# Layer norm with its rows kept on chip and split over three engines, routing interleaved with the first retention slots

### What does this kernel compute?

```python
xn = layernorm(x)                                   # no scale or shift
# retention: 16 heads of 8 features, rotated Q and K, per-head decay, group norm
Q, K, V = xn @ WQ.T, xn @ WK.T, xn @ WV.T           # per head
R = ((rot(Q) @ rot(K).T) * decay) @ V
s = group_norm(R, gamma, beta) @ WO
# mixture: 8 experts, 2 chosen for each token
logits = xn @ gate_w.T + gate_b
top_w, sel = top_k(logits, 2);  rw = softmax(top_w)
h = gelu(xn @ w1[e] + b1[e]);   y = h @ w2[e] + b2[e]   # 128 -> 512 -> 128
g = silu(sum over the two choices of rw * y)
out = x + s * g
```

### What was edited?

Normalised rows stay in SBUF, each with room for its destination, its two weights and the mark of its second expert; transposes stay in SBUF too, in the buffer that later takes the retention's output. Of each four tiles ScalarE normalises two and GpSimd two; VectorE keeps the moments. Eight input buffers are loaded ahead instead of four, the first before the tables. The gate weights are padded with zeros to 128 columns. The first half of the choosing and two filling slots stand within the layer norm; ranking and routing move to GpSimd, with the copies out of PSUM on ScalarE. The sends read the kept rows, so no rows come back from DRAM. The expert weights are loaded once routing is done. Each expert tile finds from its own number which of a row's two choices it serves.

```diff
-            def ln_load(n, b):
-                eng.dma_start(x4[:, b], by_tile(x)[:, ds(n * LG, LG), :]).then_inc(sem(f"x_in{b}"), 16)
+            def ln_load(n):
+                b = n % XB
+                if n >= XB:
+                    eng.wait_ge(sem("normalised"), n - XB + 1)
+                    eng.wait_ge(sem("late_normalised"), n - XB + 1)
+                eng.dma_start(x4[:, b], by_tile(x)[:, n * LG:(n + 1) * LG, :]).then_inc(sem(f"x_in{b}"), 16)
...
             for q in range(QPS):
-                turned_in(q)
-            rows_in(0, 0)
-            rows_in(0, 1)
+                eng.wait_ge(sem("xn_T_kept"), q // 2 + 1)
+                eng.dma_start(xin[:, q], s_all[:, 2 * q:2 * q + 2, :].rearrange("p a d -> p (a d)")).then_inc(sem(f"xn_T_in{q}"), 16)
...
+            eng.wait_ge(sem("routed"), 1)
+            eng.dma_start(stage[:, :, 0:FF], w1.rearrange("e d f -> d e f")).then_inc(sem("staged"), 16)
...
         @block.gpsimd
+            for n in range(NLN):
+                eng.wait_ge(sem(f"x_in{n % XB}"), 16 * (n // XB + 1))
+                eng.wait_ge(sem("ln_rstd"), n + 1)
+                eng.wait_ge(sem("moments"), n + 1)
+                for t in range(2, LG):
+                    ins = eng.tensor_scalar(xn[:, n * LG + t, 0:DM], x4[:, n % XB, t], bmv[:, n, t, 0:1], rstd4[:, n, t:t + 1], ALU.subtract, ALU.mult)
+                ins.then_inc(sem("normalised"), 1)
...
+            eng.wait_ge(sem("rank_kept"), 1)
+            step(eng.tensor_tensor(rank[:], rank[:], first[:].rearrange("p (o e) -> p o e", o=1).broadcast_to([P, NT, NE]), ALU.add))
+            for k, oh in enumerate((oh1, oh2)):
+                step(eng.tensor_tensor(ra[:], rank[:], oh[:], ALU.mult))
+                step(eng.tensor_tensor(tr4[:], ra[:, :, 0:4], ra[:, :, 4:8], ALU.add))
+                step(eng.tensor_tensor(tr2[:], tr4[:, :, 0:2], tr4[:, :, 2:4], ALU.add))
+                step(eng.tensor_tensor(posf[:, :, k], tr2[:, :, 0], tr2[:, :, 1], ALU.add))
+            eng.tensor_copy(posu[:], posf[:]).then_inc(sem("routed"), 1)
...
             eng.wait_ge(sem("xs_zeroed"), 16 * NZ)
-            def body(i):
-                for q in range(QPS):
-                    send(i, q)
-
-            turns(eng, NPAIR // QPS, body)
+            for t in range(NT):
+                for k in range(TOPK):
+                    j = TOPK * t + k
+                    if j >= SB:
+                        eng.wait_ge(sem(f"rows_sent{j % SB}"), 16 * (j // SB))
+                    eng.indirect_dma_start(xs_d, bass.IndirectOffsetOnAxis(ap=posu[:, t, k:k + 1], axis=0),
+                                           xn[:, t, :], None).then_inc(sem(f"rows_sent{j % SB}"), 16)
...
         @block.scalar
+            def late_normalise(n):
+                eng.wait_ge(sem(f"x_in{n % XB}"), 16 * (n // XB + 1))
+                eng.wait_ge(sem("ln_shift"), n + 1)
+                for t in range(2):
+                    ins = eng.activation(xn[:, n * LG + t, 0:DM], x4[:, n % XB, t], ACT.Identity, bias=nshift[:, n, t:t + 1], scale=rstd4[:, n, t:t + 1])
+                ins.then_inc(sem("late_normalised"), 1)
...
         @block.vector
+            eng.wait_ge(sem("weights"), 112)
+            eng.wait_ge(sem("tables"), 16)
+            for n in range(NLN):
+                shift(n)
+                if n + 2 < NLN:
+                    stats(n + 2)
+                    moments(n + 2)
+                if n == 7:
+                    projections()
+                if n >= LG + 1 and n % LG == 1:
+                    gate_out(n // LG - 1)
+                if n == 10:
+                    first_choice(0)
+                if n == 12:
+                    second_choice(0)
+                if n == EARLY:
+                    eng.wait_ge(sem("step_tables"), 16)
+                    slot(-1, 0)
+                if n == EARLY + 3:
+                    slot(-1, 1)
+            gate_out(NLN // LG - 1)
+            first_choice(1)
+            second_choice(1)
             slot(-1, 2)
-            route()
             slot(-1, 3)
-            tile_experts()
-            for q in range(QPS):
+            slot(0, 0)
...
         @block.tensor
                 for t in range(LG):
-                    ins = mm(BS[2 + par][:, t * NE:(t + 1) * NE], xT4[:, b, t * P:(t + 1) * P], gwT[:], start=True, stop=True)
+                    o = (n % LG * LG + t) * NE
+                    ins = mm(BS[2 + j % 2][:, o:o + P], s_all[:, n * LG + t, :], gwT[:], start=True, stop=True)
                 ins.then_inc(sem("gate_product"), 1)
...
+            for n in range(NLN):
+                if n + 1 < NLN:
+                    turn_rows(n + 1)
+                logit(n)
+                if n == 5:
+                    turn_weights()
+                if n == EARLY - 1:
+                    eng.wait_ge(sem("projections"), 1)
+                    slot(-1, 0)
+                if n == EARLY + 2:
+                    slot(-1, 1)
...
+            eng.wait_ge(sem("counts_kept"), 1)
+            mm(BST[:, 0:NE], ones[0:NT, :], cnt[:], start=True, stop=True).then_inc(sem("totals"), 1)
+            eng.wait_ge(sem("totals_kept"), 1)
+            slot(0, 0)
```

More of the change, by code:

```diff
@@ L25 @@
 LB = 4
+XB = 8
+EARLY = 11
+SB = 8
 NLN = NT // LG
@@ L157, in moe_retention @@
         bwo = sb("bwo", [P, DM])
-        stage = sb("stage", [P, NE, WROW])
+        stagef = sb("stagef", [P, NE * WROW])
+        stage = stagef[:].rearrange("p (e w) -> p e w", e=NE)
         zero = sb("zero", [P, ES, ROW])
@@ L166, in moe_retention @@
         place = places(work)
[L167 to L172, removed]
+        xn = place(NT, ROW)
+        place = places(xall)
+        x4 = place(XB, LG, DM)
+        bst = sb("bst", [P, NLN, LG, 6])
+        bmv = sb("bmv", [P, NLN, LG, 2])
+        std4 = sb("std4", [P, NLN, LG])
+        rstd4 = sb("rstd4", [P, NLN, LG])
+        nshift = sb("nshift", [P, NLN, LG])
         logits = sb("logits", [P, NT, NE])
-        oh1, oh2, ra, rb = (place(NT, NE) for _ in range(4))
+        place = places(stagef)
+        oh1, oh2, ra, rb, picked, rank = (place(NT, NE) for _ in range(6))
+        tr4, tr2 = place(NT, 4), place(NT, 2)
+        tri4, tri2 = place(NE, 4), place(NE, 2)
         m1 = sb("m1", [P, NT]); m2 = sb("m2", [P, NT]); mr = sb("mr", [P, NT])
-        ew = sb("ew", [P, NT]); den = sb("den", [P, NT])
-        cnt = sb("cnt", [NT, NE]); cm = place(NT, NE)[0:NT]
+        mr2 = sb("mr2", [P, NT])
+        ew = sb("ew", [P, NT]); den = sb("den", [P, NT]); odds = sb("odds", [P, NT])
+        cnt = sb("cnt", [NT, NE]); cm = place(NT, NE)[0:NT]; tot = sb("tot", [P, NE])
         tiles = sb("tiles", [P, NE]); first = sb("first", [P, NE]); last = sb("last", [P, NE])
@@ L203, in moe_retention @@
         rnT = sb("rnT", [P, 2 * P])
-        rows = sb("rows", [P, 2, 2, TOPK, ROW])
-        sidx = sb("sidx", [P, 2, 2 * TOPK], u32)
+        tcmp = sb("tcmp", [P, NET, NE]); tc4 = sb("tc4", [P, NET, 4])
         place = places(work)
@@ L214, in moe_retention @@
         yb = place(EB, ES, DM)
-        mt = sb("mt", [P, EB, ES, 2])
+        mt = sb("mt", [P, EB, ES, ROW - DM])
+        chosen, wpair = (sb(n, [P, EB, ES, TOPK]) for n in ("chosen", "wpair"))
+        slot_row, weight = (sb(n, [P, EB, ES]) for n in ("slot_row", "weight"))
         yi = sb("yi", [P, EB, ES], u32)
@@ L234, in _ @@
             eng.dma_start(tab[:, :FIRST], tables[:, :FIRST]).then_inc(sem("tables"), 16)
+            eng.dma_start(gwr[:], gate_w).then_inc(sem("gate_rows"), 16)
+            for n in range(1, 4):
+                ln_load(n)
+            eng.dma_start(gbb[:], gate_b.rearrange("(o e) -> o e", o=1).broadcast_to([P, NE])).then_inc(sem("weights"), 16)
             for i, w in enumerate((WQ, WK, WV)):
                 eng.dma_start(wrow[:, i, :], w.rearrange("h u d -> (h u) d")).then_inc(sem("weights"), 16)
-            eng.dma_start(gwr[:], gate_w).then_inc(sem("weights"), 16)
@@ L238, in _ @@
-            for b in range(LB):
-                ln_load(b, b)
-            eng.dma_start(gbb[:], gate_b.rearrange("(o e) -> o e", o=1).broadcast_to([P, NE])).then_inc(sem("weights"), 16)
+            for n in range(4, XB):
+                ln_load(n)
+            eng.dma_start(wrow[:, 3, :], WO).then_inc(sem("weights"), 16)
             eng.dma_start(gcol[:, 0:1], gamma.rearrange("(p o) -> p o", o=1)).then_inc(sem("weights"), 16)
             eng.dma_start(gcol[:, 1:2], beta.rearrange("(p o) -> p o", o=1)).then_inc(sem("weights"), 16)
-            eng.dma_start(wrow[:, 3, :], WO).then_inc(sem("weights"), 16)
@@ L244, in _ @@
             eng.dma_start(tab[:, FIRST:], tables[:, FIRST:]).then_inc(sem("step_tables"), 16)
[L247 to L254, removed]
@@ L256, in body @@
-            def body(i):
[L257 to L277, removed]
+            for n in range(XB, NLN):
+                ln_load(n)
             for q in range(QPS):
-                turned_in(q)
@@ L289, in _ @@
```

(242 more changed lines are left out.)

166 lines of the change are left out of this document (54 added, 112 removed).

### What did one profiled run look like?

One profiled execution on the slowest core, in us unless ns is written; L12 is line 12 of the kernel. 1 busy time (PEld: TensorE's weight loads), 2 busy tenths in 40 slices (PEclk: granted clock), 3 DMA queues, 4 the chain that ended last, 5 costly groups with the idle time before them and its releaser, 6 DMA issues.

```text
span 692.1 us, 24485 instructions
## 1 busy us (share of the span) xinstructions
PE 554.4 (80%) x8812; PEld 484.6 (70%) x8812; DVE 411.2 (59%) x1027; ACT 315.3 (46%) x862; POOL 303.9 (44%) x358
## 2 busy tenths in 40 slices
PE   1996567868999788889768999999999999998000
PEld 0895456656777566777647999999999999998000
DVE  2995698865999868999851333333333343332376
ACT  0332246534566545656624544544545545444121
POOL 2000000541677676776501655656655665655100
PEclk9999989987999979999978999999999999999555
DMA  7995012286323333332241777777777777772698
GB/s 231 278 301 159 9 53 84 84 228 162 105 90 107 116 100 106 98 102 88 82 142 69 250 241 234 249 254 238 252 243 247 243 248 249 247 232 93 183 303 241
DMA packets 129902, 121.87 MB, mean 176 GB/s; under 512 B 15398, under 2 KB 113201, under 8 KB 129728
## 3 DMA queue, kind: packets, MB, share of 16 engines
q1 hardware_dynamic: 117120, 100.49, 47.0%
q0 software_dynamic: 8704, 17.06, 7.5%
q10 hardware_dynamic: 4032, 3.67, 1.9%
HBM read 46.77 MB, written 32.83 MB: 115 GB/s over the span
## 4 chain that ended last, share of the span: by engine, by line
PE 69%; issue 8%; DVE 8%; ACT 7%; DMA 5%; SPq 2%; POOL 0%; DVEq 0%; POOLq 0%; ACTq 0%
PE bank L1097 18%; PE bank L1106 18%; PE bank L984 5%; PE bank L999 5%; DMA work<-y_d 4%; ACT qz L466 3%; PE bank L962 3%; PE bank L1018 3%; PE bank L945 3%; PE bank L971 3%; PE bank L1087 2%; PE bank L907 2%; PE bank L936 2%; ACT qk L460 2%; PE bank L915 1%
## 5 line engine op out<-in xcount | busy, mean ns | idle before, releaser
L409 POOL DMA_INDIRECT y_d<-work,yi x144 | 140.1, 973 | 140.2 <-DVE work L845 108.5
L392 POOL DMA_INDIRECT xs_d<-rows,sidx x128 | 127.0, 992 | 57.9 <-issue 30.6
L1097 PE MATMUL bank<-work 128*128 128x256 f32 x576 | 139.3, 386 | 2.8 <-ACT work L550 2.4
L1106 PE MATMUL bank<-work 128*128 128x128 f32 x1152 | 140.7, 276 | 0.5 <-DVE work L840 0.5
L840 DVE TENSOR_TENSOR work<-bank,work 128x256 f32<-128x256 f32 x72 | 30.6, 425 | 184.9 <-PE bank L1106 184.9
L1106 PEld LDWEIGHTS bank<-work 128*128 128x128 f32 x1152 | 134.7, 192 | 0.8 <-DVE work L840 0.7
L1097 PEld LDWEIGHTS bank<-work 128*128 128x128 f32 x576 | 105.8, 194 | 15.1 <-issue 2.6
L550 ACT ACTIVATE work<-bank,work 128x256 f32<-128x256 f32 x288 | 112.5, 480 | 0.5 <-PE bank L1097 0.4
L466 ACT ACTIVATE qz<-bank,tab 128x256 f32<-128x256 f32 x128 | 50.1, 475 | 98.5 <-PE bank L971 98.5
L543 ACT ACTIVATE work<-bank 128x256 f32<-128x256 f32 x72 | 27.6, 383 | 138.3 <-PE bank L1087 138.3
L783 DVE TENSOR_TENSOR xall<-bank,tab 128x512 f32<-128x512 f32 x128 | 79.0, 679 | 0.0
(11 more groups left out here) (120 smaller groups left out, 742.7 us busy)
## 6 DMA issues: line engine op xcount, KB each, us to landing
work<-stage SPq DMA_DIRECT2D x72, 578.0 KB, 3.5
work<-xs_d SPq DMA_DIRECT2D x72, 132.0 KB, 3.1
rows<-xn_d SPq DMA_DIRECT2D x64, 128.0 KB
work<-y_d SPq DMA_DIRECT2D x32, 256.0 KB, 4.1
work<-in_x SPq DMA_DIRECT2D x16, 256.0 KB, 4.0
xn_d<-work SPq DMA_DIRECT2D x16, 256.0 KB, 3.4
xnT_d<-work SPq DMA_DIRECT2D x16, 256.0 KB, 3.2
xall<-in_x SPq DMA_DIRECT2D x16, 256.0 KB, 3.6
```

What stands on the lines that cost most here:

```text
L392: eng.indirect_dma_start(xs_d, bass.IndirectOffsetOnAxis(ap=sidx[:, par, j:j + 1], axis=0), rows[:, par, a, k, :], None).then_inc(sem(f"ro ...
L409: eng.indirect_dma_start(y_d, bass.IndirectOffsetOnAxis(ap=yi[:, b, s:s + 1], axis=0), yb[:, b, s, :], None, bounds_check=TOPK * TOK - 1, ...
L1097: mm(BS[c][:, par * ET:(par + 1) * ET], wb[:, b, c * P:(c + 1) * P], xT[:, par], start=True, stop=True).then_inc(sem("layer1"), 1)
L1106: ins = mm(bank[:, s * DM:(s + 1) * DM], hT[:, par, c, s * P:(s + 1) * P], wb[:, b, W1W + c * DM:W1W + (c + 1) * DM], start=(c == 0), stop ...
```

### How fast was the old version?

| what | us |
|---|---|
| median of 3 runs (lowest to highest) | 694.57 (693.06 to 701.08) |
| the profiled execution: its time, its span | 693.95, 692.1 |
| busy in the span: TensorE, VectorE, ScalarE, GpSimd | 554.4, 411.2, 315.3, 303.9 |
| layer norm, 0 to 150 us: transposes L915 / gate products L907 (TensorE) | 17.7 / 27.4 |
| layer norm, VectorE: moments L608 / normalising L631 | 13.8 / 17.9 |
| GpSimd's sends L392, the whole span: busy, idle before them | 127.0, 57.9 |
| wait of the first send for the zeroed tiles of `xs_d` | 121.0 |

### What did the forecast say?

One critical path of layer norm, choice of experts and retention slots, with layer norm paced by TensorE and slots from 205 us on bound by VectorE. Sum: 694.57 - 17 - 8 = 669 us, range 654 to 683.

### Did it help?

The edit cost 3.2% of the run time.

The changed kernel is slower. Its median is 719.06 us (10 runs, 714.93 to 727.27) against 695.02 us for the kernel before (10 runs): a ratio of 1.0322, 95% interval 1.027 to 1.0374. Ratios here are of the fast executions of each kernel alone, those within 1.5% of its fastest, so they differ a little from the quotient of the medians. The profiled execution took 715.64 us, its span is 713.3 us.

A forecast was written before the change was run, and what follows sets the result against it.

The forecast's parts named there:

- The first full slot, about 17 us earlier: Start of retention: without two DRAM trips and half the choosing, the first full slot opens near 85 us, not 102.35: minus 17.
- The layer norm ended at 66.1 us, not near 62: Layer norm: starts perhaps 4 us earlier, takes in two retention slots, about 8 us of TensorE, and ends near 62 us.
- the gate products, forecast to stay at 27.4 us: Layer norm on TensorE: 128 gate products stay at 27.4 us, now 128 columns wide, still limited by loading the weights.
- The slots keep their pace: Retention from 205 us on: slots bound by VectorE, busy 24.21 of 25 us; the change cannot make them shorter.
- Another 8 us from less DMA traffic and fewer interruptions: Disturbed stretch, 145 to 160 us, and first four slots: 16 MB of row traffic goes, weight staging remains; minus 8 us.
- The sends end ahead of the retention: GpSimd: 128 sends at about 1.0 us plus 0.44 idle take some 185 us, from about 115 to 300.
- The rival named for a run without gain: Slow GpSimd routing delays sends past 130 us at 1.7 us each; experts wait: 696 us. Chance within 1%: 0.08.
- The expert stage keeps its time: Expert stage and last adds: they stay; their new small VectorE steps run in its idle time.

### Why was the prediction wrong?

The main cause of the slowdown: TensorE's retention loop (24 of the 32 full slots, four in an iteration), which the change doesn't touch, came to lie at a place in its 16 KB code blocks from which code was loaded again in every iteration. With the loop's start put at the beginning of a block and no other edit, the changed kernel takes 673.31 us instead of 719.06. That is 45.75 us, more than the 24 us by which it was slower than the kernel before. With the loop put near the end of a block, the kernel before takes 758.64 us with nothing of the change in it. How the change moved the loop is inferred: it writes out TensorE's layer norm, a loop before, as 16 steps ahead of the retention, but the place itself isn't in the trace.

Between the two profiled executions the span grew by 21.2 us (692.1 to 713.3). The first full slot opened 15.0 us earlier, the first four slots took 1.4 us more, the loop took 35.1 more, the way from its end to the opening of the last slot 1.6 less, and the rest 1.3 more.

- **The first full slot, about 17 us earlier: near.** It opens at 87.19 us in place of 102.14, 15.0 us earlier. The layer norm ended at 66.1 us, not near 62, though the gate products, forecast to stay at 27.4 us, took 20.6. TensorE waited 23.1 us in all for rows that GpSimd normalised, 9.1 of them ahead of its first transposes at 15.10 us, but GpSimd's pace of 790 ns a tile was not the bound at the end: it stood idle for 6.82 us before its last two tiles, until VectorE, which had the second filling slot to do first, gave it the last step's reciprocal at 60.38 us.
- **The slots keep their pace: wrong, and this is the step that failed.** The forecast had it that the change cannot make a slot bound by VectorE shorter, and took without a reason that it would not become longer. Its sum has no term for this, and the loop of 24 slots went from 200.9 to 236.0 us, 35.1 more. It loaded ten blocks of code in every 45 us, lost over 3 us ahead of five of its six iterations, and over one of them, 40.2 us long, had a granted clock of 0.84, where an iteration that loads no code has 1.00 and takes 30.4 us. VectorE, the bound of before with 24.21 us busy of 25, fell to 20.81 of 30.
- **Another 8 us from less DMA traffic and fewer interruptions: too large.** With both loops at the start of a block the time from the first full slot to the last is 245.0 us before and 243.1 us after: 1.9 us. The stretch in which the expert weights load stays disturbed, DMA share 0.93 and granted clock 0.83 from 120 to 140 us. The forecast put this stretch down to DMA traffic; the loop's code lands in it as well (8 blocks from 130 to 175 us in the kernel before, 6 in the changed kernel with its loop at the start of a block), and the two causes were not separated.
- **The sends end ahead of the retention: right.** GpSimd's work after them is done by 294 us, forecast about 300; the experts' first matmuls come after 380 us. The rival named for a run without gain, experts that wait for late sends, did not happen. Its price of 696 us was too high for a start at 130 us: 128 sends of 1.7 us then end near 348 us, some 11 us after the 337 us at which the experts would have begun by the forecast (361.8 in the kernel before, less 25), which makes about 680 us.
- **The expert stage keeps its time: right.** TensorE is busy 200 of 200 us there in both (420 to 620 us before, 440 to 640 after), while VectorE's busy time in these stretches rises from 69.55 to 103.47 us.

With both loops at the start of a block, the change is worth 14.9 us (688.17 to 673.31), and the runs of the two don't overlap. That has the sign of the forecast, but is less than its 25 us: the first full slot then opens 15.2 us earlier, of 17, and the other 8 are 1.9.

The signs were in the trace of the kernel before. After its first iteration its own loop took 30.2, 34.0, 35.25, 30.0 and 29.5 us for the same instructions; the third of these began after a gap of 4.34 us in which TensorE waited for nothing shown, and seven code blocks landed between 220 and 265 us. So this loop, too, was loaded again in part.

### What carries over to other kernels?

The cost of this long TensorE loop depended on where its code began, and an edit of the code ahead of a loop can move that place. So before a change is judged by its time, compare the instruction blocks and the issue gaps at the heads of untouched loops in both traces, or pin both loops, that is, put their starts at the beginning of a block; here that turned 24 us slower into 15 us faster. A loop of nearly this size is better pinned than left to chance. Where it was loaded only in part, the gain is small: the loop of the kernel before went from 200.9 to 191.9 us in the profiled executions, but its time, 688.17 us pinned against 697.3 beside it, isn't clear of the scatter between runs (685.9 to 691.95 against 684.57 to 699.47). A shorter loop was not tried.

### What did the runs show of the hardware?

The same TensorE loop took 188.8 to 253.3 us for its six iterations in the changed kernel, and 191.9 to 260.6 us in the kernel before, by the place of its code alone. Begun at a block's start, it loaded no code for 135 us; begun at place 224 of 256 it loaded nine or ten blocks of 16 KB in every 45 us. The Trainium skill, "Runtime: NRT & Kernel Launch", section "Instruction fetch mechanics", states that TensorE's instruction memory holds 128 KiB and is refilled in blocks of 16 KiB, 256 instructions; the traces agree on the block, with 69 of them for 1.13 MB, and fit the 128 KiB, as a loop of an estimated 6.6 blocks (1,680 instructions and some waits) stayed loaded. The same section of the Trainium skill has the cost of crossing into a new block as mostly hidden; in this loop the loads were not hidden, 40.2 us for an iteration with them against 30.4 us for one without. The longest gaps of the changed kernel's loop, 3.06 to 3.77 us, stood at the jump back to its first instruction; those inside this iteration were 0.88 us and less.

The stalls cost about twice their own length here. Of the 9.8 us that such an iteration took longer, 4.9 were idle time of TensorE and 4.9 longer busy time at a lower clock: right after the gap of 3.06 us the granted clock was 0.50 (1.2 GHz) from 282 to 292 us, and 1.00 (2.4 GHz) from 296 to 306 us. After a gap of 3.29 us the variance product that opens the next iteration took 1.19 us instead of 0.54 to 0.67.

GpSimd took 790 ns to normalise a 128x128 tile, ScalarE 484 ns, and VectorE, in the kernel before, 343 ns.
